# Moving one total, transposing gates by expert, a seventh late chunk and half-size one-hots in a metaformer block

## The edit

Five edits. In the scan stage TensorE adds the total of step 6 right behind `conv2`, ahead of `conv3` and the variance; VectorE does `centre2` at the end of step 5 and `norm2` at the end of step 9 (before: in the middle of step 5 and at the end of step 8), ScalarE's `square2` is a quarter step later, and the last delta sum is in step 12. One expert chunk moves from the stretch behind the sixth edge chunk into the merge, which then has seven late chunks. Each one-hot comparison is done in two halves. The gates are written by expert, so that four transposes of 128x128 give all of them, with one copy and one store, where 128 transposes, 32 copies and 32 stores were.

```diff
@@ -29,7 +29,7 @@
-PER_STEP, SIDE = 16, 4
+PER_STEP, SIDE, PARTS = 16, 4, 2
@@ -70,9 +70,9 @@
     then(v.tensor_scalar(high, tmp_high, float((OFF + NODES) // P), None, ALU.subtract))
 
 
-def one_hot(v, out, digits, values):
-
-    shape = [P, PER_STEP // SIDE, P, SIDE]
+def one_hot(v, out, digits, values, sides=PER_STEP // SIDE):
+
+    shape = [P, sides, P, SIDE]
     each = digits.rearrange("p (g c) -> p g c", c=SIDE)[:, :, None, :].to_broadcast(shape)
     return v.tensor_tensor(out, each, values[:, None, :, :].to_broadcast(shape), ALU.is_equal)
 
@@ -567,13 +567,14 @@
 SLOT = {name: slot for name, _, slot in PE_ORDER}
 BY_VECTOR = [s for s in range(STEPS) if s % 2 == 1]
 BY_GPSIMD = [s for s in range(STEPS) if s not in BY_VECTOR]
-PE_SUM = {9: (0,), 10: (1, 2), 11: (3,)}
-
-VEC_MID = {"centre": 1, "centre2": 5, "du0": 11, "du1": 12, "du3": 14}
-VEC_END = {"norm": 2, "norm2": 8, "du2": 12}
+PE_SUM = {9: (0,), 10: (1, 2), 12: (3,)}
+TOTAL_BEHIND = {6: "conv2"}
+
+VEC_MID = {"centre": 1, "du0": 11, "du1": 12, "du3": 14}
+VEC_END = {"norm": 2, "centre2": 5, "norm2": 9, "du2": 12}
 
 ACT_AT = {"square": (2, 1), "rstd": (2, 3), "x2_0": (3, 3), "x2_1": (4, 3), "u_out0": (5, 0), "u_out1": (5, 1), "u_out2": (5, 3), "u_out3": (6, 1),
-          "square2": (6, 2), "u_silu01": (7, 3), "u_silu23": (8, 3), "rstd2": (9, 0), "dbc_out": (9, 3), "soft0": (10, 1),
+          "square2": (6, 3), "u_silu01": (7, 3), "u_silu23": (8, 3), "rstd2": (9, 0), "dbc_out": (9, 3), "soft0": (10, 1),
           "h_out": (10, 3), "soft1": (11, 0), "soft2": (12, 0), "copy0": (12, 1), "soft3": (12, 3), "copy1": (13, 0), "copy2": (13, 2),
           "res_silu01": (14, 2), "copy3": (14, 3), "res_silu23": (2, 0)}
 OF_POST = ("x2_0", "x2_1", "centre2", "norm2", "square2", "rstd2", "h_out")
@@ -988,9 +989,13 @@
                         if b.pre:
                             for d in PE_SUM.get(s, ()):
                                 delta_sum(b, d)
+                        counted = False
                         for name in b.order:
                             if PE_STEP[name] == s:
                                 use(b, name)
+                                if TOTAL_BEHIND.get(s) == name and b.scan:
+                                    total(b.i, s)
+                                    counted = True
                         if s == 0 and b.post:
                             total(b.i - 1, STEPS - 1)
                         if b.scan and s == 0:
@@ -999,7 +1004,8 @@
                                 pe.wait_ge(products_v, b.i * len(BY_VECTOR))
                             spread(b, BY_VECTOR[0])
                         if b.scan and s < STEPS - 1:
-                            total(b.i, s)
+                            if not counted:
+                                total(b.i, s)
                             if s in BY_VECTOR[:-1]:
                                 spread(b, BY_VECTOR[BY_VECTOR.index(s) + 1])
                 bodies(pe, run)
@@ -1164,7 +1170,7 @@
 
 UNDER_RUNS, UNDER_ROWS, IN_SORT, UNDER_LEAVES, BEFORE_EDGES = 6, 8, 11, 1, 14
 FIXED_CHUNKS, IN_CHAIN = 6, 6
-IN_GATES, LATE, MORE = 4, 6, 2
+IN_GATES, LATE, MORE = 4, 7, 1
 EARLY = CHUNKS - LATE
 assert BEFORE_EDGES + FIXED_CHUNKS + MORE + IN_GATES == EARLY
 ROWS_IN_SORT = 30
@@ -1416,9 +1422,12 @@
                     for b in range(first, last):
                         if b >= 2:
                             dve.wait_ge(hot_used, b - 1)
-                        cols = slice(b * PER_STEP, (b + 1) * PER_STEP)
-                        one_hot(v, low_hot[b % 2][:, :, :, :], repeat_low[:, cols], values[:, :, :]).then_inc(hot_made, 1)
-                        one_hot(v, high_hot[b % 2][:, :, :, :], repeat_high[:, cols], values[:, :, :]).then_inc(hot_made, 1)
+                        for part in range(PARTS):
+                            sides = PER_STEP // SIDE // PARTS
+                            cols = slice(b * PER_STEP + part * sides * SIDE, b * PER_STEP + (part + 1) * sides * SIDE)
+                            groups = slice(part * sides, (part + 1) * sides)
+                            one_hot(v, low_hot[b % 2][:, groups, :, :], repeat_low[:, cols], values[:, :, :], sides).then_inc(hot_made, 1)
+                            one_hot(v, high_hot[b % 2][:, groups, :, :], repeat_high[:, cols], values[:, :, :], sides).then_inc(hot_made, 1)
                 dve.wait_ge(const, 7)
                 then(v.tensor_copy(values[:, :, :], node_ramp[:, :, None].to_broadcast([P, P, SIDE])))
                 dve.wait_ge(repeats_loaded, 16)
@@ -1549,7 +1558,7 @@
                 def hots(first, last):
 
                     for b in range(first, last):
-                        pe.wait_ge(hot_made, 2 * b + 2)
+                        pe.wait_ge(hot_made, 2 * PARTS * (b + 1))
                         for c in range(PER_STEP):
                             mm = nc.tensor.matmul(ps_repeats[:, 0:NT], low_hot[b % 2][:, c // SIDE, :, c % SIDE], high_hot[b % 2][:, c // SIDE, :, c % SIDE],
                                                   start=(b == 0 and c == 0), stop=(b == HOTS - 1 and c == PER_STEP - 1))
@@ -1666,10 +1675,10 @@
     mean, var = sb("node_mean", [P, NT]), sb("node_var", [P, NT])
     sc, ties = sb("expert_scores", [P, K4]), sb("ties", [P, EXPERTS * EXPERTS])
     rank, top = sb("rank", [P, K4]), sb("top", [P, NT])
-    gt = [sb(f"gates_t{k}", [EXPERTS, 512]) for k in range(4)]
+    by_expert, gt = sb("gates_by_expert", [P, EXPERTS, NT]), sb("gates_t", [P, EXPERTS, P])
     loaded, gathered, steps, exps = sem("node_loaded"), sem("seg_gathered"), sem("gate_steps"), sem("node_exps")
     var_made, gates_t, gates_out = sem("var_made"), sem("gates_transposed"), sem("gates_out")
-    stored = [sem(f"gates_stored{k}") for k in range(4)]
+    stored = sem("gates_stored")
     tie_made, weights_ready, gates_made = sem("ties_made"), sem("node_exponents"), sem("gates_made")
 
     with nc.Block() as block:
@@ -1679,11 +1688,9 @@
             sp.dma_start(last_row[:, :], tables["src"][NODES - 1:NODES, :].to_broadcast([P, SRC_F])).then_inc(loaded, 16)
             for t, d in ((gamma, w["gamma"]), (beta, w["beta"]), (bias, w["b_gat"])):
                 sp.dma_start(t[:, :], d.to_broadcast([P, GH])).then_inc(loaded, 16)
-            for k in range(NT // 4):
-                sp.wait_ge(gates_out, k + 1)
-                sp.dma_start(gates_dram[:, k * 512:(k + 1) * 512], gt[k % 4][:, :]).then_inc(stored[k % 4], 16)
-            for k in range(4):
-                sp.wait_ge(stored[k], NT // 16 * 16)
+            sp.wait_ge(gates_out, 1)
+            sp.dma_start(gates_dram.rearrange("e (k p) -> k e p", p=P), gt[:, :, :]).then_inc(stored, 16)
+            sp.wait_ge(stored, 16)
 
         @block.gpsimd
         def _(pool):
@@ -1782,12 +1789,9 @@
             do(v.tensor_tensor(sc[:, :], sc[:, :], rank[:, :], ALU.mult))
             do(v.tensor_reduce(top[:, :], kh(sc[:, :]), AX, ALU.add))
             do(v.reciprocal(top[:, :], top[:, :]))
-            v.tensor_tensor(kh(sc[:, :]), kh(sc[:, :]), over_h(top[:, :]), ALU.mult).then_inc(gates_made, 1)
-            for k in range(NT // 4):
-                dve.wait_ge(gates_t, 4 * k + 4)
-                if k >= 4:
-                    dve.wait_ge(stored[k % 4], k // 4 * 16)
-                v.tensor_copy(gt[k % 4][:, :], psc[k % 2][0:EXPERTS, :]).then_inc(gates_out, 1)
+            v.tensor_tensor(by_expert[:, :, :].rearrange("p e k -> p k e"), kh(sc[:, :]), over_h(top[:, :]), ALU.mult).then_inc(gates_made, 1)
+            dve.wait_ge(gates_t, EXPERTS)
+            v.tensor_copy(gt[:, :, :], psc[0][:, :].rearrange("k (e p) -> k e p", p=P)).then_inc(gates_out, 1)
 
         @block.scalar
         def _(act):
@@ -1822,10 +1826,8 @@
                 for k in range(UNITS + LAG):
                     early.products(pe, c, k)
             pe.wait_ge(gates_made, 1)
-            for k in range(NT):
-                if k % 4 == 0 and k >= 8:
-                    pe.wait_ge(gates_out, k // 4 - 1)
-                nc.tensor.transpose(psc[k // 4 % 2][0:EXPERTS, (k % 4) * P:(k % 4 + 1) * P], sc[:, k * EXPERTS:(k + 1) * EXPERTS], ident[:, :]).then_inc(gates_t, 1)
+            for e in range(EXPERTS):
+                nc.tensor.transpose(psc[0][:, e * P:(e + 1) * P], by_expert[:, e, :], ident[:, :]).then_inc(gates_t, 1)
 
 Y_RING = 4
```

## The program it belongs to

```
x = x + conv_ref(ln_c(x))          # Mamba: in_proj, conv of 4 taps, silu, scan, out_proj
t = to_tokens(x)
t = t + ffn_ref(ln_t(t))

# conv_ref
u = silu(conv(u) + conv_b)
dt, Bm, Cm = split(u @ x_proj)
delta = softplus(dt @ dt_proj + dt_b)
state = exp(delta*A) * state + delta*Bm*u      # 16 states, 512 channels, 4096 steps
y = (state * Cm).sum(n) + u * D
out = (y * silu(res)) @ out_proj

# ffn_ref
h = x @ W_gat                                  # 4 heads x 4 experts
e = leaky_relu(a_src[src] + a_dst[dst])
alpha = softmax of e over the edges of each dst
agg = segment_sum(h[src] * alpha, dst) + b_gat
scores = layernorm(agg).mean over heads
w = softmax of the top 2 of 4 scores
out = sum over experts: gate * (gelu(x @ W1 + b1) @ W2 + b2)
```

## The kernel as it stood

| | before |
|---|---|
| median of 3 runs | 6323.09 us |
| profiled execution | 6320.8 us, span 6319.0 us |
| TensorE busy | 5384.1 us (85%) |
| VectorE busy | 5001.3 us (79%) |
| GpSimd busy | 4502.5 us (71%) |
| ScalarE busy | 3190.7 us (50%) |
| scan stage, 60 to 3850 us | TensorE 3208.64, VectorE 3421.72, GpSimd 3453.43 us busy |
| merge, 5935 to 6200 us | TensorE 263.67 of 265 us busy, DMA engines 97%, 350 GB/s |

### Its profile

The page is one execution under the profiler, slowest core; times in us unless marked ns, Lnnn a source line. Parts: engine busy times, 40 slices in busy tenths (PEclk is TensorE's granted clock), DMA queues, the critical chain, the costliest instruction groups (busy, mean ns, idle before and its releaser), DMA issues. The chain is left out here.

```text
span 6319.0 us, 62072 instructions
## 1 busy us (share of the span) xinstructions
PE 5384.1 (85%) x16436; PEld 2197.0 (35%) x16436; DVE 5001.3 (79%) x5285; ACT 3190.7 (50%) x5160; POOL 4502.5 (71%) x1746
## 2 busy tenths in 40 slices
PE   7888898888889888888888759998789877968996
PEld 2232222322323222232222224444657533423442
DVE  4989989999998999999999969998766544321788
ACT  5767677776776767777677622222001122222221
POOL 5999999999999999999999920000778777746000
PEclk8888887888878888788887879999789989989998
DMA  4445444444444444444444451111210222221497
GB/s 96 108 102 117 105 111 107 106 113 107 108 107 105 113 107 108 107 110 109 107 108 107 111 210 47 50 53 44 49 38 19 46 44 50 52 54 49 172 348 290
DMA packets 298324, 647.08 MB, mean 102 GB/s; under 512 B 123010, under 2 KB 137858, under 8 KB 292258
## 3 DMA queue, kind: packets, MB, share of 16 engines
q1 hardware_dynamic: 244034, 535.14, 33.3%
q10 hardware_dynamic: 20448, 76.56, 3.1%
q0 software_dynamic: 33536, 32.32, 2.7%
HBM read 240.27 MB, written 135.07 MB: 59 GB/s over the span
## 5 line engine op out<-in xcount | busy, mean ns | idle before, releaser
L858 DVE TENSOR_TENSOR_SCAN hb<-da,carry,hb 128x512 f32<-128x512 f32 x2048 | 2481.7, 1264 | 171.1 <-ACT da L1116 160.7
L770 POOL TENSOR_TENSOR hb<-delta_du_by_state,b_by_state 128x2048 f32<-128x2048 f32 x512 | 2312.2, 4535 | 177.6 <-PE psy L983 102.2
L1116 ACT ACTIVATE da<-delta_du_by_state,a_by_state 128x512 f32<-128x512 f32 x2048 | 1373.5, 684 | 543.0 <-DVE hb L858 475.1
L775 POOL TENSOR_TENSOR hb<-hb,c_by_state 128x2048 f32<-128x2048 f32 x256 | 1157.0, 4520 | 41.9 <-ACT carry L1130 40.6
L1186 POOL DMA_INDIRECT src_rows<-node_src,s_idx x512 | 551.5, 1077 | 856.1 <-DMA s_idx<-edge_src_sorted 700.4
L1242 ACT ACTIVATE e_hid<-e_up,b 128x512 f32<-128x512 f32 x512 | 350.7, 687 | 1529.6 <-PE e_up L1224 1525.1
L1224 PE MATMUL e_up<-e_xn,w 128*128 128x512 f32 x2048 | 1006.0, 617 | 58.4 <-DMA e_xn<-x_normed 40.4
L983 PE MATMUL psy<-hb,fold 128*32 128x512 f32 x4096 | 684.1, 747 | 407.0 <-POOL hb L775 252.5
L1233 PE MATMUL e_down<-e_hid,w 128*128 128x512 f32 x2048 | 968.0, 597 | 39.2 <-ACT e_hid L1242 39.2
L1224 PEld LDWEIGHTS e_up<-e_xn,w 128*128 128x128 f32 x2048 | 400.1, 200 | 526.0 <-issue 523.1
L841 DVE TENSOR_TENSOR hb<-hb,c_spread 128x2048 f32<-128x2048 f32 x256 | 578.5, 2260 | 0.4 <-ACT carry L1130 0.4
(11 more groups left out here) (325 smaller groups left out, 5942.8 us busy)
## 6 DMA issues: line engine op xcount, KB each, us to landing
delta_du_by_state<-delta_du SPq DMA_DIRECT2D x2048, 128.0 KB, 2.4
early_expert_outputs<-e_y ACTq DMA_DIRECT2D x104, 512.0 KB, 2.6
y_in<-early_expert_outputs SPq DMA_DIRECT2D x26, 2048.0 KB, 17.9
b_by_state<-b_c_rows SPq DMA_DIRECT2D x128, 256.0 KB, 5.2
y_gates<-gates SPq DMA_DIRECT2D x32, 1024.0 KB, 13.7
x_in<-in_x SPq DMA_DIRECT2D x32, 512.0 KB, 3.8
c_by_state<-b_c_rows SPq DMA_DIRECT2D x128, 128.0 KB, 5.6
x<-in_x SPq DMA_DIRECT2D x32, 512.0 KB, 3.6
```

What stands on the lines that cost most here:

```text
L770: g.tensor_tensor(hb[s % 4][:, :, :], rep[d % 2][:, :, 1, :], bt[par][:, gr:gr + 1, :].to_broadcast([P, QB, T]), ALU.mult).then_inc(dbu_ma ...
L775: g.tensor_tensor(hb[s % 4][:, :, :], hb[s % 4][:, :, :], ct[par][:, gr // 2:gr // 2 + 1, :].to_broadcast([P, QB, T]), ALU.mult).then_inc( ...
L858: v.tensor_tensor_scan(hb[s % 4][:, q, :], da[DA_OF[e]][:, :], hb[s % 4][:, q, :], carry[:, QB * d + q, gr:gr + 1], ALU.mult, ALU.add).the ...
L1116: f(da[DA_OF[e]][:, :], rep[d % 2][:, q, 0, :], ACT.Exp, scale=a_rep[:, QB * d + q, gr:gr + 1]).then_inc(da_made, 1)
```

## Expected

Each stage had its own bound: GpSimd and VectorE both about 90% busy in the scan stage, DMA at the merge's end. 55 + 40 + 20 + 20 - 18 = 117 us off 6323 gave 6208 us, range 6145 to 6270.

## On the chip

The kernel now needs 0.74% less time.

The changed kernel takes 6272.58 us (median of 4 runs, 6270.74 to 6275.19) against 6318.82 us for the kernel before beside it (median of 4): ratio 0.9926 [0.9909, 0.9943]. It is 46 us faster where 117 were forecast, and 2.6 us above the range.

A forecast was written before the change was run, and what follows sets the result against it.

The forecast's parts named there:

- The scan stage: Scan stage, 31 bodies: two waits go, part returns at total 8, leaving 1.7 us a body, about 55 us gained.
- the waits for total 6 and for the second mean: In each scan body, GpSimd's 3.21 us wait for total 6 and VectorE's for the second mean can both go.
- What came back at total 8: Scan stage: later norming holds h, TensorE adds total 8 behind it, GpSimd waits there; 1.7 us a body stay won.
- The centring: Scan stage: VectorE's wait for the second mean can go, counted within the 1.7 us a body, about 55 us.
- The rival: Scan stage: norming in step 9 stalls TensorE before total 8, costing 93 us; halves bring nothing; about 6375 us; slower: 0.04.
- The one-hots: Leaf gathers and placing of scores: half-size comparisons halve the excess of 1292 ns over 0.94 us, bringing 20 us.
- the 62 us forecast behind that stage: Everything after the scan stage: edge chunks 40, one-hots 20 and gates 20 us gained, merge 18 us lost.
- The edge chunks: Edge stage: one expert chunk less frees TensorE 55 us earlier, but the last source rows limit it; about 40 us stay.
- The gates and the merge: Gates: 32 rounds, 27 us, become about 5, gaining 20 us; merge: seven late chunks instead of six, about 18 us longer.

## Review

### Why the prediction was wrong

Names in this part: "total s" is TensorE's sum of the output products of step s, which frees a buffer that GpSimd needs. `conv2`, `conv3`, the variance and h (the small product of the normed chunk) are TensorE's products between the totals. "Norming" and "centring" are VectorE's `norm2` and `centre2`. The "carry" of a step is ScalarE's copy of its last scan states, which GpSimd's output product waits for.

**The scan stage: the sign was wrong, and that is more than the whole miss.** The step that failed was this: the waits for total 6 and for the second mean can both go, part of it comes back at total 8, and 1.7 us a body are left, about 55 us in all. Both waits did go. The stage grew from 3742.8 to 3789.3 us all the same, because GpSimd bounds it and its idle time rose from 142.8 to 190.0 us. Two terms of the sum were wrong. What came back at total 8 was nearly all of what went at total 6: GpSimd waited 102.2 us for totals before and 93.5 after. And a wait for the carry, which the sum had at nothing, grew from 40.6 to 96.5 us.

**Main cause: total 6 was brought forward, to a place where it delays `conv3`, while the norming was made later.** Times of the kernel with the rest of the change in place, the ratio to the kernel before, and the length of the scan stage:

| | norming at the end of step 8 | norming at the end of step 9 |
|---|---|---|
| total 6 behind the variance | 6229.82, 0.9858, stage 3745.5 (centring, squaring and last delta sum also back) | 6234.90, 0.9874, stage 3746.8 |
| total 6 behind `conv3` | 6216.67, 0.9844, stage 3729.2 | 6272.73, 0.9931, stage 3781.8 |
| total 6 behind `conv2` | 6256.29, 0.9897, stage 3772.7 | 6272.58, 0.9926, stage 3789.3 (the change) |

With the norming in step 9, bringing total 6 forward costs 38 us in both places tried. With the norming in step 8 it depends on the place: behind `conv2`, as in the change, it still costs 26 us, and behind `conv3` it gains 9 us (by the ratios) to 13 us (by the medians). The intervals of the ratios overlap there, but the stage is 16 us shorter too. Late norming costs 5 us with total 6 late, 16 with total 6 behind `conv2`, and 56 with total 6 behind `conv3`. The mechanism, read from the waits: h waits for the norming (2.90 us in one body after, 85.5 us in 30), and total 8 stands behind h in TensorE's list. A GpSimd that gets past total 6 sooner reaches total 8 sooner, and total 8 comes no sooner. So the wait moves instead of going: 3.21 us at total 6 in one body before, 3.70 us at total 8 in one body after.

**A second wait, at the place chosen.** Between the conv products total 6 also pushes `conv3` back by its own 1.06 us and whatever it waits for. ScalarE's wait for `conv3` went from 0.5 to 50.7 us, its list ran later, and the carry of step 8 reached GpSimd 3.20 us late. With total 6 moved behind `conv3` the wait for the carry fell from 96.5 to 8.5 us, but with the norming late the time stayed (6272.73), since the wait for totals rose to 172.3. With the norming in step 8 the same move is worth 33 us (by the ratios) to 40 us (by the medians), and the wait for the carry fell from 123.4 to 21.0 us. Two waits covered each other, so taking away one alone looked small: 16 us for the norming, nothing for the place.

**The centring was worth nothing.** The forecast counted VectorE's wait for the second mean (65.9 us before) as time to be won. With the centring put back alone that wait is 58.6 us and the kernel takes 6270.57 us, as good as the same. The engine that bounds the stage did not wait for it.

**The rival had the mechanism and not its size.** The strongest rival that the prediction named said that norming in step 9 stalls TensorE ahead of total 8, so that each body loses 3 us, 93 us in all. That stall is there, 2.90 us. It was priced as if it cost by itself; by itself (total 6 late) it costs 5 us, and up to 56 where total 6 no longer holds GpSimd up. The rival also had the halved one-hots at nothing, and they gave 45.5 us.

**The one-hots: right mechanism, the term was less than half its size.** The forecast was that comparisons of half the size halve what they add to the leaf gathers and to the placing of scores, 20 us. The kernel with whole one-hots and all else changed took 6318.09 us, 45.5 more than the change, which is as much as the change's whole net gain. The sum itself was too small for its own condition: with half of the excess over 0.94 us gone, the 64 leaf gathers at 1292 ns and the 64 at 1269 ns give 11 us each and the 128 scatters of scores at 1426 ns another 31, 53 in all. Measured, the leaf gathers fell to 1041 and 968 ns (half would be 1116 and 1105), a scatter to 1271 (half would be 1183), and the source-row gathers, which the sum left out, from 551.5 to 525.7 us in all. These four groups together fell by 81 us, from 898.0 to 817.0. With whole one-hots they take 894.4, so 77 of the 81 us are the halves'. Not all of it was won: GpSimd's waits for VectorE between these transfers grew from 14.4 us with whole one-hots to 49.2 with halves (8.6 and 11.7 in the leaf gathers, 28.9 ahead of the scatters). That leaves about 43 us, near the 45.5 measured.

GpSimd's transfers are stretched while VectorE compares: a scatter takes 0.98 us undisturbed, 1.97 beside comparisons of 1.21 us and 1.50 beside comparisons of 0.68 us. The excess of 0.99 us became 0.52. The Trainium skill, page "SBUF — State Buffer", section "SBUF: two separate sides", says that VectorE and GpSimd share a port pair as an exclusive lock, held for a whole instruction, and that a VectorE operation with two inputs in SBUF takes it against a GpSimd operation that reads SBUF. The comparison has two inputs in SBUF and the scatter takes its row numbers from SBUF; by that rule half the instruction halves the hold, and the traces agree in size. That this lock is what holds the scatter is not shown by any run.

**Luck.** The miss is smaller than it would have been: the undersized term for the one-hots hid 24 us of the wrong sign of the scan stage. With the 62 us forecast behind that stage the kernel would have been some 15 us faster and not 46, by an estimate from the two traces (62 less 46.5). The prediction's sum itself gives 6206 us and not 6208, which changes nothing.

**The edge chunks: right, read from the traces.** Without the halves the last edge chunks are 38 us shorter (137.0 to 99.2 us) where one expert chunk less was to give 40, and for the reason given: the last chunk's source rows take over as the limit, with a wait of 6.62 us for them in the changed kernel. The halves added 10 us more there.

**The gates and the merge: right, read from the traces.** The gates stretch fell by 19.7 us (20 forecast) and the merge grew by 17.9 (18 forecast). No run put either back alone.

**What stays open.** Between late norming with total 6 late (6234.90) and with total 6 behind `conv3` (6272.73) GpSimd idles 30 us longer, though h waits the same 101.1 us in both. About half as much is seen in h itself, which takes 73.8 us in 30 bodies in the one and 89.0 in the other: its granted clock was 0.75 to 0.80 in three bodies with total 6 late, and 0.50 to 0.71 in four with it behind `conv3`. Where the rest comes from is not shown. Nor is it known why, once the norming is late, the place behind `conv2` costs no more than the place behind `conv3`.

### What to carry to other kernels

Where one engine bounds a stage, bringing forward what it waits for pays only as far as the next thing that it waits for has also been brought forward: list its releasers in order through the body, and don't delay anything that stands ahead of a later one. Add up the bounding engine's idle time over the stage and compare it with the stage's length; here the stage's length less GpSimd's waits for totals and carries was 3596 to 3604 us in all nine kernels. If two waits can cover each other, try them together as well as singly. And where VectorE works beside indirect transfers of GpSimd, try cutting its long two-input operations in two: here that gave 45.5 us.

### What the hardware showed that was not expected

In one body of the kernel after, TensorE ran at the lower of its two clock levels behind the stall ahead of h. Windows of the kernel after: stretch, its length, busy us of PE, PEld, DVE, ACT and POOL with counts, granted clock, DMA share, GB/s:

```profile
2082.50:2086.20 3.70, 3.70 (x13) 1.09 (x16) 1.84 (x2) 3.65 (x8) 0.92 (x1) 1.00 0.00 0
2087.70:2091.60 3.90, 1.07 (x4) 0.24 (x2) 3.90 (x5) 3.40 (x6) 3.90 (x2) 0.86 0.00 0
2091.60:2095.20 3.60, 3.53 (x17) 3.51 (x17) 3.60 (x4) 2.16 (x5) 3.60 (x1) 0.50 0.44 164
2095.20:2099.20 4.00, 4.00 (x12) 0.83 (x11) 4.00 (x3) 2.72 (x6) 0.42 (x1) 0.50 0.77 159
```

The same part of one body with the norming in step 8 and total 6 behind `conv3`:

```profile
1492.80:1494.80 2.00, 2.00 (x18) 1.92 (x17) 2.00 (x3) 1.53 (x4) 2.00 (x2) 1.00 0.08 24
1494.80:1498.00 3.20, 3.11 (x13) 0.69 (x12) 2.93 (x3) 3.17 (x7) 3.20 (x1) 1.00 0.80 223
```

Behind the wait of 2.90 us the granted clock is 0.50, the lower of its two levels (1.2 GHz), through h and total 8: h takes 3.58 us against 1.97 in the other body, the pair of small products behind it 2.07 against 1.12, total 8 1.94 against 1.07. The Trainium skill, page "TensorE: Matmul & The Clock Gate", section "What's actually happening", describes two such states, 1.2 GHz after idling and 2.4 GHz in sustained work; the rows of these two bodies agree.

But the stall does not explain all of the low clock. The kernel before has no wait ahead of h, and in the body in which GpSimd waits 3.21 us for total 6 the products behind h are:

```profile
2065.41 1.23 PE L961 MATMUL psg<-dt_b_c,w_dt 32*128 32x512 f32 x2
2066.57 1.94 PE L983 MATMUL psy<-hb,fold 128*32 128x512 f32 x8
```

Total 8 takes 1.94 us there too, at a granted clock of 0.64 over 2065.4 to 2068.5 us. It does so in 27 of the 31 bodies before, and in 19 of 31 with the norming in step 8 and total 6 behind `conv3`. What goes along with the stall is seen in h and the pair: h takes 67.7 us in 30 bodies before and 90.5 after, 0.76 us more a body, and the pair takes 2.07 us in 30 of 31 bodies after and in 12 before. Not every body pays the same: in four bodies in a row, from 1976 to 2324 us of the kernel after, h takes 2.50, 3.58, 2.56 and 3.58 us behind waits of 2.80 to 2.90 us.

Cutting the comparisons in two made VectorE's part only a little dearer: two halves of 0.69 us against 1.22 us, 0.16 us a comparison, 54 us of busy time in all. How much of GpSimd's longer waits for VectorE comes from that, and how much from GpSimd being there sooner, was not tried.
